# Expert results sent back to token order by indirect stores per pair, through six z buffers

**Profile.** How to read it: one execution, slowest core, us unless ns; L and a number is a source line. 1 busy time by engine, 2 the same in 40 slices (tenths; PEclk the granted TensorE clock), 3 DMA queues, 4 the chain that set the end, 5 groups by cost and what they waited for, 6 DMA issues and landing times. The chain is left out here.

```text
span 965.3 us, 17700 instructions
## 1 busy us (share of the span) xinstructions
PE 853.3 (88%) x5476; PEld 477.3 (49%) x5477; DVE 658.2 (68%) x1527; ACT 476.2 (49%) x686; POOL 303.6 (31%) x392
## 2 busy tenths in 40 slices
PE   7979799999999999999999997898898899999300
PEld 4645444444444444444444432787557778877200
DVE  6428778888888888888888870489793121376364
ACT  3523266666666666656666566465223444444100
POOL 3423312211122111221112211552577400464473
PEclk9979999999999999999999999899799999999755
DMA  8774854455744367425754100226126655776442
GB/s 287 192 199 145 165 67 62 101 103 67 132 58 102 41 133 120 68 38 108 132 68 56 13 1 3 86 66 198 71 104 214 222 148 147 208 210 211 159 134 88
DMA packets 82471, 114.07 MB, mean 118 GB/s; under 512 B 8944, under 2 KB 60400, under 8 KB 82416
## 3 DMA queue, kind: packets, MB, share of 16 engines
q1 hardware_dynamic: 57808, 78.01, 38.7%
q0 software_dynamic: 6720, 18.88, 6.1%
q10 hardware_dynamic: 17888, 16.41, 5.1%
HBM read 62.55 MB, written 50.33 MB: 117 GB/s over the span
## 5 line engine op out<-in xcount | busy, mean ns | idle before, releaser
L658 ACT ACTIVATE work<-ps 128x1024 f32<-128x1024 f32 (+3 forms) x384 | 293.8, 811 | 180.4 <-PE ps L725 180.2
L335 DVE TENSOR_REDUCE m_neg<-ps 128x1 f32<-128x512 f32 (+3 forms) x432 | 265.4, 662 | 25.2 <-PE ps L320 14.9
L629 POOL TENSOR_SCALAR_AFFINE_SELECT work<-work 128x512 f32<-128x512 f32 x128 | 81.3, 635 | 389.0 <-ACT work L658 384.6
L317 PE MATMUL ps<-stacks 96*128 96x512 bf16 (+3 forms) x528 | 151.0, 330 | 1.5 <-DVE m_neg L335 1.5
L725 PE MATMUL ps<-stacks 99*128 99x512 bf16 (+3 forms) x528 | 124.8, 329 | 6.3 <-PEq L371 4.7
L335 DVE TENSOR_REDUCE m_neg_late<-ps 128x1 f32<-128x384 f32 (+3 forms) x176 | 106.7, 636 | 26.5 <-PE ps L320 26.5
L740 PE MATMUL ps<-work,vg 128*32 128x512 f32 (+3 forms) x1056 | 112.5, 498 | 1.6 <-POOL work L629 1.6
L320 PE MATMUL ps<-mask_b,ident_b 128*128 128x128 bf16 x512 | 99.6, 221 | 0.0
L317 PEld LDWEIGHTS ps<-stacks 96*128 96x128 bf16 x528 | 49.6, 97 | 95.1 <-DVE m_neg L335 50.1
L1418 PE MATMUL ps<-wgu,work 128*128 x384 | 92.0, 383 | 0.0
L1240 DVE TENSOR_TENSOR work<-work,ps 128x256 f32<-128x256 f32 x48 | 20.2, 421 | 104.3 <-ACT work L1059 104.3
(11 more groups left out here) (143 smaller groups left out, 1100.2 us busy)
## 6 DMA issues: line engine op xcount, KB each, us to landing
stacks<-qk_parts SPq DMA_DIRECT2D x132, 128.0 KB, 6.4
qk_parts<-work SPq DMA_DIRECT2D x32, 384.0 KB, 2.9
y_sorted<-work SPq DMA_DIRECT2D x8, 1536.0 KB, 9.7
work<-y_sorted SPq DMA_DIRECT2D x48, 256.0 KB, 3.2
z_sorted<-work ACTq DMA_DIRECT2D x48, 256.0 KB, 3.6
wgu<-qk_parts SPq DMA_DIRECT2D x60, 128.0 KB, 6.3
work<-in_xT SPq DMA_DIRECT2D x8, 512.0 KB, 5.3
work<-in_x SPq DMA_DIRECT2D x8, 512.0 KB, 3.9
```

The lines of the kernel that those rows point to most:

```text
L317: mm = pe.matmul(dst, qs[r][0:KS, h0 + m, qt * P:(qt + 1) * P], ks[r][0:KS, h0 + m, half * CH:half * CH + w], start=True, stop=not diag)
L335: dve.tensor_reduce(dst, ps[:, bank, 0:heads * w].rearrange("p (h k) -> p h k", h=heads), AX.X, ALU.max, negate=True).then_inc(reduced, 1)
L629: pool.affine_select(out=blk_, in_=blk_, compare_op=ALU.is_ge, fill=0.0, base=0, pattern=[[0, GH], [1, P]], channel_multiplier=-1).then_in ...
L658: act.activation(probs[:, s + 2 * pair:s + 2 * pair + 2, off:CH], ps[:, SCORE_BANK + 2 * pair:SCORE_BANK + 2 * pair + 2, off:CH], ACT.Exp, ...
```

**Timings so far.**

| | before |
|---|---|
| time, median of 3 (lowest to highest) | 965.57 us (965.14 to 967.9) |
| the profiled execution's own time | 967.08 us |
| its span in the profile | 965.3 us |
| busy TensorE / VectorE / ScalarE / GpSimd | 853.3 / 658.2 / 476.2 / 303.6 us |
| last z store issued | 902.71 us |
| first combine of the second section | 910.60 us |
| last normalising of the second section begins | 956.87 us |

**Computes.**

```python
scores = jax.nn.sigmoid(x @ gate_w)
_, selected = jax.lax.top_k(scores + expert_bias[None, :], K)      # K = 2
top_scores = take_along_axis(scores, selected, axis=1)
top_scores = top_scores / (top_scores.sum(-1, keepdims=True) + 1e-20)
shared = silu(x @ shared_gate_w) * (x @ shared_up_w) @ shared_down_w
comb = zeros((T, E)).at[arange(T)[:, None], selected].add(top_scores)
for e in range(E):
    g, u = split(x @ experts_gate_up[e], 2, axis=-1)
    routed = routed + comb[:, e:e + 1] * (silu(g) * u @ experts_down[e])
out = layernorm(x + shared + routed)
```

**Change tried.** Each row of `y_sorted` gets four more words, which hold the number of its token and pick (`ROW = D + 4`); rows that no token fills hold the number of a row in a spare area. VectorE takes these numbers out of the loaded rows (`take_home`), and GpSimd stores each block's result by them straight into token order in `z_back`, two indirect stores a pair, through six z buffers. A tile's two result rows are then loaded by one plain transfer on SyncE's queue, through eight buffers. Of the second section's 32 y stores, 12 are issued before the first pair is sent home and two behind each of the first ten pairs. The first section's combining begins at turn 33 in place of 29, four tiles in three turns. The second section is normalised on ScalarE, which also stores it. The fill during attention writes rows with numbers in place of zeros.

```diff
 PAIRS = SECTIONS * SEC_PAIRS
-FILLS = 4
-ZEROS = 1024
-ZSLOTS = 5
+ROW = D + 4
+TRASH = TOPK * TILES * P
+TRASHES = 12
+FILLS = SEC_BLOCKS // TRASHES
+ZSLOTS = 8
+ZS = 6
...
@@ -239,8 +242,11 @@
         iota_blk = sb("iota_blk", [P, SEC_BLOCKS], F32)
         minus_half = sb("minus_half", [P, CT], F32)
 
...
-                sp.wait_ge(zero_ready, 1)
-                with sp.Fori(0, FILLS) as j:
-                    for q in range(STACKS):
-                        step(STACKS * j + q + 1, (q + 1) % STACKS)
-                        if q < SECTIONS:
-
-                            part = SEC_ROWS // FILLS
-                            sp.dma_start(y_sorted[q][bass.ds(j * part, part), :]
-                                         .rearrange("(p a) d -> p (a d)", p=P)
-                                         .rearrange("p (a d) -> p a d", a=part * D // (P * ZEROS)),
-                                         zero.unsqueeze(1).broadcast_to((P, part * D // (P * ZEROS), ZEROS)))\
-                                .then_inc(zero_stored, 16)
-                step(13, 13 % STACKS)
+                sp.wait_ge(blank_ready, 2)
+                for i in range(1, 14):
+                    step(i, i % STACKS)
+                    g, fill = divmod(i - 1, FILLS)
+                    if g < SECTIONS:
+                        sp.dma_start(y_sorted[g][fill * P * TRASHES:(fill + 1) * P * TRASHES, :]
+                                     .rearrange("(b p) d -> p b d", p=P), blank).then_inc(blank_stored, 16)
                 step(14, 14 % STACKS, load=False)
                 step(15, 15 % STACKS, more=False)
-                sp.wait_ge(zero_stored, 16 * SECTIONS * FILLS)
...
-                pool.memset(zero, 0.0).then_inc(zero_ready, 1)
+                pool.memset(blank, 0.0).then_inc(blank_ready, 1)
+                pool.wait_ge(blank_ready, 1)
+                pool.iota(blank[:, :, D:ROW].bitcast(I32), [[P, TRASHES], [0, ROW - D]], base=TRASH,
+                          channel_multiplier=1).then_inc(blank_ready, 1)
...
-            ys = [piece(512 * r, 2, D) for r in range(2)]
-            zs = [piece(3584 + 512 * r, 2, D) for r in range(2)]
-
-            zg = [piece(4608 + 512 * r, TOPK, D) for r in range(ZSLOTS)]
-            acc = [yT[r][:, :, :].rearrange("p c t -> p (c t)").rearrange("p (t d) -> p t d", d=D) for r in range(2)]
-            acc.append(piece(7168, CT, D))
+            ys = [piece(2 * ROW * r, 2, ROW) for r in range(2)]
+            home = small("home", [P, 2 * PAIRS], U32)
+            zg = [piece(3600 + 512 * r, TOPK, D) for r in range(ZSLOTS)]
+            acc_all = stacks[:, :, :, :, :].rearrange("p a b c d -> p (a b c d)").bitcast(F32) \
+                .rearrange("p (t d) -> p t d", d=D)
+            acc = [acc_all[:, c * CT:(c + 1) * CT, :] for c in range(CHUNKS)]
+            zs = [acc_all[:, SEC_TILES + 2 * r:SEC_TILES + 2 * r + 2, :] for r in range(ZS)]
+            moments2 = [small(f"second_moments{r}", [P, CT, 2]) for r in range(CHUNKS)]
+            shift2 = [moments2[c][:, :, 0] for c in range(CHUNKS)]
...
-            z_rows = [z_sorted[g].rearrange("(n p) d -> p n d", p=P) for g in range(SECTIONS)]
-
-            LAST_FROM = SEC_PAIRS + 5
+            z_tiles = z_back[0:TRASH, :].rearrange("(j t p) d -> p t j d", j=TOPK, p=P)
+
+            LAST_FROM = SEC_PAIRS + 9
+            SENT_BEFORE = 12
             COUNT_BANK = 7
-            NORM_BEHIND = CT + 2
+            NORM_BEHIND = 2 * CT + 2
+
+            def last_tiles(t, tiles=SEC_TILES):
+
+                low, high = [4 * (s - LAST_FROM) // 3 for s in (t, t + 1)]
+                return [u for u in range(low, high) if 0 <= u < tiles]
...
+                def load_z(u):
+                    wait_count(sp, both_added, u - ZSLOTS + 1)
+                    sp.dma_start(zg[u % ZSLOTS], z_tiles[:, u]).then_inc(gathered[u % ZSLOTS], 16)
+
+                def store(c):
+                    sp.wait_ge(out_ready, c + 1)
+                    sp.dma_start(o_v[:, c * CT:(c + 1) * CT, :], acc[c]).then_inc(out_stored[c], 16)
+
+                def z_complete(g):
+                    for r in range(ZS):
+                        sp.wait_ge(z_stored[r], 32 * (g + 1) * SEC_PAIRS // ZS)
+
+                def beside_rows(n):
+                    if n == LAST_FROM:
+                        z_complete(0)
+                    for u in last_tiles(n):
+                        load_z(u)
                 for g in range(SECTIONS):
                     def load_rows(n, k2, r):
                         wait_count(sp, ysT_ready, n - 1)
+                        wait_count(sp, home_ready, n - 1)
                         sp.dma_start(ys[r], y_rows[g][:, bass.ds(2 * n - g * SEC_BLOCKS, 2), :])\
                             .then_inc(ys_loaded[r], 16)
 
-                    sp.wait_ge(scattered[g], 16 * TOPK * SEC_TILES)
-                    staggered(sp, [(0, load_rows)], SEC_PAIRS, base=g * SEC_PAIRS)
-                for c in range(SEC_CHUNKS, CHUNKS):
-                    sp.wait_ge(out_ready, c + 1)
-                    sp.dma_start(o_v[:, c * CT:(c + 1) * CT, :], acc[c % len(acc)]).then_inc(out_stored[c], 16)
+                    for j in range(TOPK):
+                        for q in range(2):
+                            sp.wait_ge(scattered[g][j][q], 16 * SEC_TILES // 2)
+                    staggered(sp, [(0, load_rows)], SEC_PAIRS, base=g * SEC_PAIRS,
+                              until=LAST_FROM if g else None, beside=beside_rows if g else None)
+                store(0)
+                store(1)
+                z_complete(1)
+                for u in range(SEC_TILES, TILES):
+                    load_z(u)
+                    if u in (SEC_TILES + ZSLOTS, SEC_TILES + ZSLOTS + 2):
+                        store(2 + (u - SEC_TILES - ZSLOTS) // 2)
...
-                def scatter(t):
-                    g = t // SEC_TILES
-                    for j in range(TOPK):
+                def write_ids(j, low, high):
+
+                    pool.iota(y_ids[:, low:high, :], [[P, high - low], [0, ROW - D]], base=(j * TILES + low) * P,
+                              channel_multiplier=1).then_inc(ids_written, 1)
+
+                def scatter(g, i):
+
+                    j, t = divmod(i, SEC_TILES)
+                    q, first = divmod(t, SEC_TILES // 2)
+                    t += g * SEC_TILES
+                    if j == 1 and first == 0:
+                        pool.wait_ge(scattered[g][0][q], 16 * SEC_TILES // 2)
+                        write_ids(1, t, t + SEC_TILES // 2)
+                        pool.wait_ge(ids_written, 2 * g + q + 2)
+                    pool.indirect_dma_start(
+                        out=y_sorted[g], out_offset=bass.IndirectOffsetOnAxis(ap=row_of[:, j, t:t + 1], axis=0),
+                        in_=y_rows_all[:, t, :], in_offset=None).then_inc(scattered[g][j][q], 16)
+
+                def send_home(n):
+                    pool.wait_ge(home_ready, n + 1)
+                    pool.wait_ge(z_copied, n + 1)
+                    for k in range(2):
                         pool.indirect_dma_start(
-                            out=y_sorted[g], out_offset=bass.IndirectOffsetOnAxis(ap=row_of[:, j, t:t + 1], axis=0),
-                            in_=y_all[:, t, :], in_offset=None).then_inc(scattered[g], 16)
-
-                def gather(u):
-                    wait_count(pool, both_added, u - ZSLOTS + 1)
-                    for j in range(TOPK):
-                        pool.indirect_dma_start(
-                            out=zg[u % ZSLOTS][:, j, :], out_offset=None, in_=z_sorted[u // SEC_TILES],
-                            in_offset=bass.IndirectOffsetOnAxis(ap=row_of[:, j, u:u + 1], axis=0))\
-                            .then_inc(gathered[u % ZSLOTS], 16)
-
-                def second_deviation(c):
-                    r = c % 2
+                            out=z_back, out_offset=bass.IndirectOffsetOnAxis(ap=home[:, 2 * n + k:2 * n + k + 1], axis=0),
+                            in_=zs[n % ZS][:, k, :], in_offset=None).then_inc(z_stored[n % ZS], 16)
+
+                def second_deviation(c, shifted=False):
+
+                    r = c
                     pool.wait_ge(moments2_ready, CT * c + CT)
                     pool.tensor_scalar(rstd2[r][:, :], moments2[r][:, :, 1], EPS, None, ALU.add)\
                         .then_inc(rstd2_step, 1)
                     pool.wait_ge(rstd2_step, c + 1)
-                    pool.tensor_tensor(rstd2[r][:, :], rstd2[r][:, :], minus_half[:, :], ALU.pow)\
-                        .then_inc(rstd2_ready, 1)
-
-                def store(c):
-                    pool.wait_ge(out_ready, c + 1)
-                    pool.dma_start(o_v[:, c * CT:(c + 1) * CT, :], acc[c % len(acc)]).then_inc(out_stored[c], 16)
-
+                    last = pool.tensor_tensor(rstd2[r][:, :], rstd2[r][:, :], minus_half[:, :], ALU.pow)
+                    if shifted:
+                        last.then_inc(shift_step, 1)
```

(172 more changed lines are left out.)

**Effect.**

| | before | after |
|---|---|---|
| time, median of 8 | 965.48 us (962.92 to 969.73) | 942.29 us (939.5 to 946.37) |
| span of the profiled execution | 965.3 us | 938.5 us |
| first y store on GpSimd | 682.07 | 679.16 |
| first z copy, last z copy on ScalarE | 738.49, 902.09 | 736.77, 891.36 |
| first and last combine behind the pairs | 910.60, 953.70 | 902.16, 925.71 |

What follows compares the result with a forecast made beforehand. The prediction took TensorE to bound the pairs at 3.5 us each and VectorE, instead of GpSimd, the new tail; the tail ending at 951 plus costs ahead of it, less overlap, gave 953 us, range 944 to 963.

Steps and rivals of the forecast that it cites:

- The tail: Behind the last pair: first data near 911, 16 VectorE tiles of 1.75 us, combining done at 939, end at 951.
- The step that failed: Stage of expert pairs: TensorE sets the pace, 18 matmuls and 3.5 us a pair, busy 95%.
- The costs ahead of the tail: Losses before the last pair ends, from z buffers, blank fill and VectorE's work; less overlap they turn 951 into 953 us.
- Six z buffers: First ten pairs: GpSimd has 5.1 us a pair against 3.5, which six buffers just hold; perhaps 1 us lost.
- VectorE's and SyncE's extra work from pair 33 on: From pair 33: VectorE gets 1.33 tiles a pair, 3.2 to 3.7 us of work, perhaps costing TensorE 1 or 2 us.
- The fill during attention: Start of attention: the longer blank fill may add 1 us.
- The strongest way to a slower kernel: Beside busy pairs: indirect stores take GpSimd 1.7 us, not 1.26; its 116 transfers end at 935, giving 980 us; slower 0.06.

**Why the prediction was wrong.**

The change made the kernel 23.2 us faster, and the prediction had 12.5 (953 us, range 944 to 963). Two causes carry the gain. One was forecast: the tail behind the last expert pair got 16.1 us shorter in the profiles (VectorE's tiles there take 1.57 us each in place of 2.87), because plain loads on SyncE's queue take the place of GpSimd's indirect loads. With those loads put back on GpSimd the kernel after took 967.2 us, 24.9 more. The other was not: the 48 expert pairs took 9.0 us less (154.6 us in place of 163.6 from the first to the last z copy), because the plain z store of 256 KB a pair had slowed the register loads that fetch the expert numbers on TensorE's queue, and it is gone. The loads took 845 ns on average before and 663 after. With a store of that size given back the kernel after took 955.7 us and the loads 893 ns, with one of 512 bytes 942.9 us and 665 ns.

**The tail, point by point.** The prediction let it last 48.3 us (902.7 to 951); it lasted 46.5. The first combine came 10.2 us behind the last z copy, not 8.3: GpSimd issued five indirect stores from the start of that copy on, not two, the last at 896.7. VectorE took 1.57 us a tile, not 1.75, 2.9 us less over 16 tiles. From the end of the last tile to the end of the span it took 11.2 us, where 12 was forecast. The three parts make 46.5. The mechanism was right: VectorE, not GpSimd, sets the pace there. One number was read carelessly: the 2.46 us between the first two combines was taken for the pace of all, but 15 tiles took 43.1 us, 2.87 each, since GpSimd computes deviations in between. The sum of the new tail counts VectorE's tiles and not these, so this did no harm in it.

**The step that failed** is the first: "TensorE sets the pace: 306 matmuls in 60 us, 18 a pair, so 3.5 us a pair, busy 95%". The count is right, but the prediction took 3.5 us for the time that the matmuls of a pair need. From it followed that the stage of pairs can only lose, and the costs gave it 2 to 3 us more. It gained 9.0. The removal of the plain z store had no term in the sum. The matmuls of a pair need 3.25 us, and the trace of before had this too: its first z copies came at 738.49, 741.74 and 744.99, 3.25 apart. The 95% hid a gap, 0.3 us a pair on average, in front of the row turning, which the chain of waits calls "issue". With the loads of the expert numbers taken out of the kernel before, its pairs took 150.2 us from first to last z copy in place of 163.6, and the kernel 950.7 us; so these loads cost the kernel before 13.4 us in the pairs. None is quicker than 529 ns in any trace here, and two stand in each turn. Of the Trainium skill, the page "DMA: Bandwidth & Descriptors", section "Latency and other measured facts", gives a register load from a tensor a floor of about 600 ns; the shortest here lie below it, at 529 to 534 ns, so the floor of this case is the measured one. How they grow beside full-size transfers stands in the traces alone: 845 ns on average (1,612 at most) with the z store on ScalarE's queue, 744 with it on SyncE's, 663 without it, 893 with it added to the kernel after.

**Where the store is issued.** Moving the plain z stores of the kernel before from ScalarE's to SyncE's queue gained 8.0 us (957.5 us). SyncE's turns were written out for it and the stores may leave at another moment, so the queue and the moment aren't told apart. The Trainium skill, "Trainium Kernel Development and Optimization", section "Key Constraints", says that issuing from several engines only saves issue time, since all transfers run on the same 16 DMA engines. Here the kernel that issues from both queues is the slower one, so the measurement decides against that as a full account. That a second queue's transfers overlap the first's, and that this is what slows the register loads, fits the numbers but isn't shown. The amount of traffic alone doesn't slow them: from 780 to 840 us the kernel after moved 196 GB/s and the kernel before 169, and its register loads took 671 ns on average there against 805. What in a plain transfer of full size does it is open.

**The costs ahead of the tail.** Six z buffers: forecast 1 us, measured 3.0. ScalarE waited five times for a buffer, 11.8 us in all, because GpSimd spends 5.1 us a pair on the first ten; the seven turns between the z copies at 779.02 and 804.80 took 25.8 us where 22.75 was due. VectorE's and SyncE's extra work from pair 33 on: forecast 1 or 2 us, measured 3.4: the twelve turns from 843.80 to 886.16 took 42.4 us where 39.0 was due, of which the waits name 1.9 us, in three waits of TensorE for row loads; the rest is not resolved. The fill during attention: forecast 1 us, measured none, 478.1 us from the first to the last score matmul against 478.3. So these cost 6.4 us in place of 3 to 4. The stretch shrank by 9.0 us all the same, since the kernel before had spent 14.8 us over 3.25 us a pair, nearly all of it on TensorE's queue, and since the last three z copies came 0.6 us closer together.

**The strongest way to a slower kernel**, indirect stores of 1.7 us beside busy pairs, didn't come about: they took 0.96 us at the median with 0.30 between them, and only 4 of the 96 took more than 1.05 (1.25 at most).

**Two other causes for the pairs.** That ScalarE's loop stretched them fell when the loop was written out in the kernel before (964.3 us). That ScalarE's issue of the z store did it fell when a 512-byte transfer at the same place left the kernel after at 942.9 us, and again when the kernel before, with its z stores in place and the expert numbers known, ran its pairs at 3.25 us.

**What to carry to other kernels.**

A busy share of 95% doesn't show that the engine's work is the bound: add up the matmuls of one turn, compare with the shortest turn in the trace, and ask what stands in the engine's queue in front of the gap. Loads of runtime numbers into registers sit on that queue. In this kernel they took 0.53 us at best and up to 1.94 us beside full-size transfers, so a turn with several of them should leave room for their slow case. Where a tail waits for one indirect transfer after another, put the scattering into a stage where GpSimd has time, and leave the tail plain loads that another engine issues.

**What the hardware showed that was not expected.**

A register load on TensorE's queue is not of fixed length: 529 ns at the shortest, 1,943 at the longest, the average moving from 663 to 893 ns with one plain transfer of 256 KB a pair added, and staying at 665 with one of 512 bytes. The same 256 KB a pair sent as two indirect stores by GpSimd, as in the kernel after, left it at 663. Indirect stores of 128 rows on GpSimd kept a pace of 1.26 us both alone and beside VectorE, ScalarE and TensorE at work.
